# Seven of 44 one-hot matrices move from VectorE to ScalarE, and two table loads to ScalarE's DMA queue

## The chip, the cores and the metric

The kernel runs on one core of a Trainium2 chip. The metric is the device time of one execution in microseconds (us); lower is better.

## What is computed

The reference is the interaction part and the top of a recommendation model, for a batch of 512 samples. Each sample has 26 integer ids. Id f selects a row of 128 floats from table f. With the sample's dense vector these are 27 vectors; all 351 dot products of two different ones, followed by the dense vector itself, go through three layers.

```
e = stack([tbl_f[ids[:, f]] for f in range(26)], axis=1)      # 512 x 26 x 128
c = concatenate([e, r_dense_x[:, None, :]], axis=1)           # 512 x 27 x 128
z = einsum('bfd,bgd->bfg', c, c)[:, upper triangle]           # 512 x 351
h = concatenate([z, r_dense_x], axis=1)                       # 512 x 479
h = maximum(h @ W_top1 + b_top1, 0)                           # 479 -> 512
h = maximum(h @ W_top2 + b_top2, 0)                           # 512 -> 256
y = h @ W_top3                                                # 256 -> 1
```

## The kernel before

**Two ways to fetch rows.** Sixteen fields (among them all with 12,500 rows or more) are gathered by 64 indirect DMAs that GpSimd (POOL) issues, four tiles of 128 samples by sixteen fields (line 254). The other ten (`LOOK_FIELDS`), whose tables have 1000 or 1250 rows, are loaded whole and looked up by matmul: TensorE (PE) multiplies a chunk of 128 table rows by a one-hot matrix, whose entry is 1 where a sample's id is that row's number. Tables are taken in five couples j = 0 to 4 (tables 2j and 2j+1). A table of a couple has `STEPS` = 8, 8, 8, 10, 10 chunks, so there are 44 steps q, numbered through all couples (`STEP0` = 0, 8, 16, 24, 34, 44).

**One step.** VectorE (DVE) makes the one-hot of a step for both tables of the couple at once, 128 x 1024 (`make_hot`, line 470): it compares `ids_wide`, the ids of the couple broadcast to all partitions, with a column of row numbers. `onehot` is a ring of `RING` = 7 such buffers; a buffer is made anew only when the step that used it is done (`step_used`). PE then runs four matmuls of 512 columns (line 275): for each of the two tables the chunk's `high` part and its `low` part. The two parts exist because the matmul reads a reduced float: ScalarE (ACT) rounds a whole table to `high` (`make_high`, line 545), and DVE makes `low` = table - high (`make_low`, line 460). Couple 0 begins with four high chunks of either table and then their low chunks (`HEAD_STEPS` = 4).

**Order of the work.** Every engine has a hand-written order. ACT: `make_high` of tables 0 to 3, `save_look(0)` (copy of couple 0's result out of PSUM, after its last step), tables 4 and 5, `save_x`, `save_look(1)`, tables 6 and 7, `save_look(2)`, tables 8 and 9, `save_look(3)`, then the copies of the transposed gathered rows (`save_turn`). DVE: four one-hots, `low` 0 and 1, four one-hots, and for each later couple `low` 2j, one one-hot, `low` 2j+1, the rest of its one-hots. PE: some matmuls on zeros that warm it (line 372 and `CODE_SHIFT` = 9 more on line 377), couple 0, the transposes of x, couples 1 to 4 (in couple 4 the transposes of four groups of gathered rows are mixed in, after every second of the first eight steps, each waiting for the copy of the group two before it), and then gram, packing and layers for the four tiles. In the last tile, between `gram(3, 1)` and the transposes of the packed pairs, `keep_clock(3)` (line 443) runs three matmuls on zeros while DVE packs.

**Loads.** SyncE (SP) issues the other loads from one queue, in this order: `ids_rows`, wide 0, tables 0 and 1, wide 1, tables 2 and 3, x, tables 4 and 5, wide 2, table 6, wide 3, tables 7 and 8, wide 4, table 9, weights (`wide` is `ids_wide`, 512 KB each; a table is 512 KB or 640 KB). `ids_wide` has two buffers: wide j waits until all one-hots of couple j-2 are made (line 204). Tables share an arena with earlier ones: table 6 waits for step 8 to be used, tables 7 and 8 for 16, table 9 for 24 (line 211).

Of the kernel before, what the change touches and what calls it, by code (L numbers as in the profile page):

```python
# [8 lines left out]
ALU = mybir.AluOpType  # L9
ACT = mybir.ActivationFunctionType  # L10

P = 128
# [23 lines left out]
COUPLES = NL // 2  # L36
STEPS = [CHUNKS[2 * j] for j in range(COUPLES)]
STEP0 = [sum(STEPS[:j]) for j in range(COUPLES + 1)]
RING = 7
WIDE_HELD = 2  # L40
HEAD_STEPS = 4
CODE_SHIFT = 9
assert all(CHUNKS[2 * j] == CHUNKS[2 * j + 1] for j in range(COUPLES))


# [65 lines left out]
def build(nc, ids_gather, ids_look, x, tables, looks, w1, b1, w2, b2, w3, out):  # L111
    with ExitStack() as ctx:
# [6 lines left out]
        ident = sb("ident", [P, P])  # L119
        zeros = sb("zeros", [P, P])  # L120
        row_ids = sb("row_ids", [P, len(CHUNK_KINDS), MAX_CHUNKS])
        ids_rows = sb("ids_rows", [P, TILES * NG], I32)
        ids_wide = sb("ids_wide", [P, WIDE_HELD, 2 * BATCH], I32)

# [2 lines left out]
        low = sb("low", [P, ARENA, D], F32R)  # L127
        high = sb("high", [P, ARENA, D], F32R)
        onehot = sb("onehot", [P, RING, 2 * BATCH], F32R)
        rows = sb("rows", [P, TILES * NG, D])  # L130
        x_rows = sb("x_rows", [P, TILES, D])
        dense = sb("dense", [P, BATCH])
# [25 lines left out]
        blank = sem("blank")  # L158
        consts_ready = sem("consts_ready")
        zeros_ready = sem("zeros_ready")  # L160
        high_ready = sem("high_ready")
        low_ready = sem("low_ready")
        hot_ready = sem("hot_ready")
        step_used = sem("step_used")
        look_saved = sem("look_saved")
        last_look_saved = sem("last_look_saved")
# [33 lines left out]
        def _(sp):  # L200
            def wide_dma(j):
                if j >= WIDE_HELD:

                    sp.wait_ge(hot_ready, STEP0[j - WIDE_HELD + 1])
                sp.dma_start(ids_wide[:, j % WIDE_HELD, :],
                             ids_look[j * 2 * BATCH:(j + 1) * 2 * BATCH].rearrange("(o n) -> o n", o=1)
                             .to_broadcast([P, 2 * BATCH])).then_inc(wide_landed[j], 16)
# [6 lines left out]

            sp.dma_start(ids_rows[:], ids_gather).then_inc(ids_landed, 16)
            wide_dma(0)
            table_dma(0)
            table_dma(1)
            wide_dma(1)
            table_dma(2)  # L220
            table_dma(3)
# [38 lines left out]
        def _(pe):  # L260
            def look_up(j):
# [6 lines left out]
                for f, name, k in order:  # L268
                    i = 2 * j + f
                    if f == 0 and name == "high":  # L270
                        pe.wait_ge(hot_ready, STEP0[j] + k + 1)
                    if k == 0:
                        pe.wait_ge(high_ready if name == "high" else low_ready, i + 1)
                    weights = part(high if name == "high" else low, i)[:, k, :]
                    mm = nc.tensor.matmul(look_ps[:, j % 2 * 2 + f, :], weights,  # L275
                                          onehot[:, (STEP0[j] + k) % RING, f * BATCH:(f + 1) * BATCH],
                                          start=(name == "high" and k == 0),
                                          stop=(name == "low" and k == STEPS[j] - 1))
                    if f == 1 and name == "low":
                        mm.then_inc(step_used, 1)  # L280
                    if j == COUPLES - 1 and f == 1 and name == "low" and k % 2 == 1 and k < 2 * NGROUPS:
                        turn(0, k // 2)
# [157 lines left out]
            turn(3, 3)  # L440
            gram(3, 0)
            gram(3, 1)
            keep_clock(3)
            turn_pairs(3, 0)
            turn_pairs(3, 1)
            layer1_pairs(3, 0)
# [8 lines left out]
        def _(dve):  # L455
# [7 lines left out]
            def make_hot(j, k):  # L463
                if k == 0:
                    dve.wait_ge(wide_landed[j], 16)
                q = STEP0[j] + k
                if q >= RING:

                    dve.wait_ge(step_used, q - RING + 1)
                nc.vector.tensor_scalar(onehot[:, q % RING, :], ids_wide[:, j % WIDE_HELD, :],  # L470
                                        row_ids[:, kind(j), k:k + 1], None, ALU.is_equal).then_inc(hot_ready, 1)

            def pack(t):
                dve.wait_ge(gram_done, t + 1)
# [38 lines left out]
            nc.vector.memset(zeros[:], 0.0).then_inc(zeros_ready, 1)  # L513
            nc.vector.memset(pairs[:, PAIRS:], 0.0)
            dve.wait_ge(consts_ready, len(CHUNK_KINDS))
            for k in range(HEAD_STEPS):
                make_hot(0, k)
            make_low(0)
            make_low(1)
            for k in range(HEAD_STEPS, STEPS[0]):  # L520
                make_hot(0, k)
            for j in range(1, COUPLES):
                make_low(2 * j)
                make_hot(j, 0)
                make_low(2 * j + 1)
                for k in range(1, STEPS[j]):
                    make_hot(j, k)
            dve.wait_ge(step_used, STEP0[COUPLES])
            copy(vecs[:, :, NL - 1, :], look_ps[:, (COUPLES - 1) % 2 * 2 + 1, :].rearrange("p (b o) -> p b o", o=2)
# [9 lines left out]
        def _(act):  # L539
            copy = nc.scalar.copy  # L540

            def make_high(i):
                act.wait_ge(table_landed[i], 16)

                copy(part(high, i), part(table, i)).then_inc(high_ready, 1)  # L545

            def save_look(j):
                act.wait_ge(step_used, STEP0[j + 1])
# [37 lines left out]
                copy(y[:, t * P:(t + 1) * P], look_ps[0:1, 0, P:2 * P]).then_inc(y_saved, 1)  # L586


            act.wait_ge(zeros_ready, 1)
            nc.scalar.activation(y[:, 0:P], zeros[0:1, :], ACT.Relu)  # L590
            make_high(0)
            make_high(1)
            make_high(2)
            make_high(3)
            save_look(0)
            make_high(4)
            make_high(5)
            save_x()
            save_look(1)
            make_high(6)  # L600
            make_high(7)
            save_look(2)
            make_high(8)
            make_high(9)
            save_look(3)
            save_turn(0, 0)
            save_turn(0, 1)
            save_turn(0, 2)
            save_turn(0, 3)
# [76 lines left out]
```

## Time and profile before

| | us |
|---|---|
| median of 3 runs | 109.38 |
| the three runs | 109.36, 109.38, 111.06 |
| the profiled execution's own time | 111.06 |
| its span, first to last instruction | 109.2 |
| PE busy | 99.5 |
| DVE busy | 57.2 |
| ACT busy | 34.6 |
| POOL busy | 68.6 |

The span is the time between the first and the last instruction of the profiled execution; its own time is 1.9 us longer. The profiled execution is the slowest of the three.

### The profile page before, as it was taken

Reading aid. Unit: us, or ns where it says so; the run is one execution under the profiler, and the core shown is the slowest. Engines: PE = TensorE matmul, PEld = TensorE weight load, DVE = VectorE, ACT = ScalarE, POOL = GpSimd, SP = SyncE. Lnnn points to the kernel's source line nnn. Section 1 sums busy time; section 2 is a strip of 40 time slices with the busy share of each in tenths; the row PEclk is TensorE's granted clock in tenths of the full one; section 3 lists DMA queues with packets and bytes.
Section 4 is the critical chain, followed back from the end, with each engine's and each line's share of the span. In section 5 each row is a group of like instructions: output and inputs, shape, how many; then the busy total and the mean of one; then the engine's idle time right before and its main releaser. Section 6 shows DMA issues by size and latency. Waiting matters only on the chain.

```text
span 109.2 us, 3405 instructions
## 1 busy us (share of the span) xinstructions
PE 99.5 (91%) x1532; PEld 84.6 (77%) x1532; DVE 57.2 (52%) x113; ACT 34.6 (32%) x59; POOL 68.6 (63%) x72
## 2 busy tenths in 40 slices
PE   6995999999998999999899699999999899756992
PEld 6993888887875887888688599879987798655980
DVE  0069999999999999970200731071204530061130
ACT  5016336708416043222520520153412244201022
POOL 3778777777787787777776777777777760000000
PEclk9999999999999999999999999999999999997699
DMA  2999999656968992112212112212122111000000
GB/s 57 194 381 395 364 388 370 245 186 211 376 228 245 392 305 59 48 54 62 59 53 56 48 50 75 56 48 54 48 75 56 50 48 30 0 6 6 0 0 4
DMA packets 6001, 14.68 MB, mean 134 GB/s; under 512 B 1889, under 2 KB 2913, under 8 KB 5858
## 3 DMA queue, kind: packets, MB, share of 16 engines
q1 hardware_dynamic: 3938, 10.26, 27.1%
q0 software_dynamic: 2048, 4.20, 13.4%
q8 instruction: 12, 0.20, 0.7%
q14 instruction: 3, 0.02, 0.1%
HBM read 14.45 MB, written 0.00 MB: 132 GB/s over the span
## 4 chain that ended last, share of the span: by engine, by line
PE 49%; DVE 36%; DMA 7%; ACT 3%; issue 2%; SPq 1%; DVEq 0%
DVE onehot L470 19%; PE gram_ps L310 13%; PE look_ps L341 11%; DVE low L460 10%; PE look_ps L275 8%; PE look_ps L351 7%; DMA table<-tbl_dram 7%; PE turn_ps L296 5%; DVE dots L478 4%; DVE pairs L492 3%; PE look_ps L321 2%; PE look_ps L333 2%; ACT high L545 1%; PE look_ps L360 1%; ACT vecs L554 1%
## 5 line engine op out<-in xcount | busy, mean ns | idle before, releaser
L254 POOL DMA_INDIRECT rows<-tbl_dram,ids_rows x64 | 67.7, 1058 | 20.4 <-issue 19.2
L275 PE MATMUL look_ps<-onehot,high 128*128 128x512 f32 x88 | 33.7, 401 | 1.4 <-ACT high L545 1.2
L275 PE MATMUL look_ps<-onehot,low 128*128 128x512 f32 x88 | 32.9, 392 | 0.1
L470 DVE TENSOR_SCALAR onehot<-ids_wide,row_ids 128x1024 fp32r<-128x1024 int32 x44 | 30.0, 742 | 5.4 <-DMA ids_wide<-ids_look_dram 5.4
L275 PEld LDWEIGHTS look_ps<-onehot,high 128*128 128x128 f32 x88 | 16.3, 188 | 6.0 <-DVE onehot L470 2.2
L275 PEld LDWEIGHTS look_ps<-onehot,low 128*128 128x128 f32 x88 | 16.5, 188 | 3.8 <-DVE low L460 0.6
L478 DVE STREAM_TRANSPOSE dots<-gram_ps 128x352 f32<-128x352 f32 (+2 forms) x12 | 5.6, 466 | 19.8 <-PE gram_ps L310 19.8
L545 ACT CAST high<-table 128x1024 fp32r<-128x1024 f32 (+1 forms) x10 | 11.3, 1138 | 14.7 <-DMA table<-tbl_dram 14.7
L565 ACT COPY vecs<-turn_ps 128x512 f32<-128x512 f32 x16 | 9.4, 594 | 15.1 <-PE turn_ps L296 15.1
L310 PE MATMUL gram_ps<-vecs 128*27 128x27 f32 x1024 | 12.8, 195 | 1.5 <-ACT vecs L565 0.7
L341 PE MATMUL look_ps<-pairs_t,w_sb 128*128 128x128 f32 x96 | 13.5, 297 | 0.2 <-ACT pairs_t L571 0.2
L310 PEld LDWEIGHTS gram_ps<-vecs 128*27 128x27 f32 x1024 | 10.8, 108 | 3.8 <-ACT vecs L565 0.9
L341 PEld LDWEIGHTS look_ps<-pairs_t,w_sb 128*128 128x128 f32 x96 | 13.0, 214 | 0.5 <-ACT pairs_t L571 0.5
L460 DVE TENSOR_TENSOR low<-table,high 128x1024 fp32r<-128x1024 f32 (+1 forms) x10 | 13.2, 1319 | 0.2 <-ACT high L545 0.2
L296 PE MATMUL turn_ps<-ident,rows 128*128 128x128 f32 x64 | 9.7, 277 | 0.0
L351 PE MATMUL look_ps<-h,w_sb 128*128 128x128 f32 x64 | 8.3, 281 | 0.0
L296 PEld LDWEIGHTS turn_ps<-ident,rows 128*128 128x128 f32 x64 | 7.4, 140 | 1.2 <-issue 0.4
L351 PEld LDWEIGHTS look_ps<-h,w_sb 128*128 128x128 f32 x64 | 7.6, 191 | 0.3 <-DVE h L505 0.2
L551 ACT COPY vecs<-look_ps 128x1024 f32<-128x1024 f32 x4 | 4.4, 1094 | 10.0 <-PE look_ps L275 10.0
L333 PE MATMUL look_ps<-ident,pairs 128*128 128x128 f32 x12 | 3.6, 313 | 3.4 <-DVE pairs L492 3.4
L576 ACT ACTIVATE h<-look_ps,b_sb 128x128 f32<-128x128 f32 x8 | 2.5, 364 | 10.8 <-PE look_ps L341 10.8
L333 PEld LDWEIGHTS look_ps<-ident,pairs 128*128 128x128 f32 x12 | 1.7, 147 | 4.7 <-DVE pairs L492 4.4
(34 smaller groups left out, 49.6 us busy)
## 6 DMA issues: line engine op xcount, KB each, us to landing
table<-tbl_dram SPq DMA_DIRECT2D x6, 512.0 KB, 9.9
ids_wide<-ids_look_dram SPq DMA_DIRECT2D x5, 512.0 KB, 5.1
table<-tbl_dram SPq DMA_DIRECT2D x4, 640.0 KB, 4.9
rows<-tbl_dram,ids_rows POOLq DMA_INDIRECT x64, 4.3
w_sb<-w_dram SPq DMA_DIRECT2D x1, 1024.0 KB, 9.2
w_sb<-w_dram SPq DMA_DIRECT2D x1, 512.0 KB, 7.8
x_rows<-x_dram SPq DMA_DIRECT2D x1, 256.0 KB, 10.5
ids_rows<-ids_gather_dram SPq DMA_DIRECT2D x1, 32.0 KB, 1.9
```

Of the source, the lines that this page charges most:

```text
L254: nc.gpsimd.indirect_dma_start(rows[:, t * NG + i, :], None, tables[GATHER_FIELDS[i]], bass.IndirectOffsetOnAxis(ap=ids_rows[:, t * NG + i ...
L275: mm = nc.tensor.matmul(look_ps[:, j % 2 * 2 + f, :], weights, onehot[:, (STEP0[j] + k) % RING, f * BATCH:(f + 1) * BATCH], start=(name == ...
L296: mm = nc.tensor.transpose(turn_ps[:, n % 2, i * P:(i + 1) * P], rows[:, t * NG + g * GROUP + i, :], ident[:])
L310: mm = nc.tensor.matmul(gram_ps[32 * j:32 * j + SLOTS, b, q * SLOTS:(q + 1) * SLOTS], v, v, start=True, stop=True)
L333: nc.tensor.transpose(turned_pairs(c), pairs[:, c * P:(c + 1) * P], ident[:]).then_inc(pairs_turned, 1)
L341: mm = nc.tensor.matmul(h1_cols(n), w1_sb[:, c, n * P:(n + 1) * P], pairs_t[:, c, :], start=False, stop=(c == PAIR_CHUNKS - 1), skip_group ...
L351: mm = nc.tensor.matmul(look_ps[:, m, 0:P], w2_sb[:, n, m * P:(m + 1) * P], h1[:, n, :], start=(n == 0), stop=(n == N1 - 1))
L460: nc.vector.tensor_tensor(part(low, i), part(table, i), part(high, i).bitcast(F32), ALU.subtract).then_inc(low_ready, 1)
L470: nc.vector.tensor_scalar(onehot[:, q % RING, :], ids_wide[:, j % WIDE_HELD, :], row_ids[:, kind(j), k:k + 1], None, ALU.is_equal).then_in ...
L478: nc.vector.transpose(dots[:, first:first + count, :], products[:, first:first + count]).then_inc(dots_ready, 1)
L545: copy(part(high, i), part(table, i)).then_inc(high_ready, 1)
L565: copy(tile_vecs(t, slice(s, s + GROUP)), turn_ps[:, n % 2, :].rearrange("p (s b o) -> p b s o", s=GROUP, o=2)).then_inc(turn_saved, 1)
```

## The change

Of each couple the last one or two steps' one-hots (`ACT_STEPS` = 1, 1, 1, 2, 2, in all seven of 44) are made by ACT in two activations: |id - row| into a new buffer `apart`, then relu(1 - that). The second waits for the first, and the first waits for the second of the one-hot before. `minus_ids`, the negated row numbers, are made by two small DVE instructions ahead of the one-hots. The semaphore `hot_ready` is split into `hot_dve` and `hot_act`; PE and the reloads of `ids_wide` wait accordingly. Where ACT's new work stands in its order is seen in the diff. The ring shrinks from 7 to 6. Tables 0 and 1 are issued from ACT's own queue ahead of its other work, no longer by SP between wide 0 and wide 1. `CODE_SHIFT` goes from 9 to 11, and the last `keep_clock` from 3 to 4.

```diff
-RING = 7
+ACT_STEPS = [1, 1, 1, 2, 2]
+DVE_STEPS = [STEPS[j] - ACT_STEPS[j] for j in range(COUPLES)]
+DVE_STEP0 = [sum(DVE_STEPS[:j]) for j in range(COUPLES + 1)]
+ACT_STEP0 = [sum(ACT_STEPS[:j]) for j in range(COUPLES + 1)]
+RING = 6
-CODE_SHIFT = 9
+CODE_SHIFT = 11
...
                 if j >= WIDE_HELD:
-                    sp.wait_ge(hot_ready, STEP0[j - WIDE_HELD + 1])
+                    sp.wait_ge(hot_dve, DVE_STEP0[j - WIDE_HELD + 1])
+                    sp.wait_ge(hot_act, ACT_STEP0[j - WIDE_HELD + 1])
...
             wide_dma(0)
-            table_dma(0)
-            table_dma(1)
             wide_dma(1)
...
                     if f == 0 and name == "high":
-                        pe.wait_ge(hot_ready, STEP0[j] + k + 1)
+                        if k < DVE_STEPS[j]:
+                            pe.wait_ge(hot_dve, DVE_STEP0[j] + k + 1)
+                        else:
+                            pe.wait_ge(hot_act, ACT_STEP0[j] + k - DVE_STEPS[j] + 1)
...
-            keep_clock(3)
+            keep_clock(4)
...
+            for n, chunks in enumerate(CHUNK_KINDS):
+                nc.vector.tensor_scalar(minus_ids[:, n, 0:chunks], row_ids[:, n, 0:chunks], -1.0, None, ALU.mult
+                                        ).then_inc(minus_ready, 1)
...
-            for k in range(HEAD_STEPS, STEPS[0]):
+            for k in range(HEAD_STEPS, DVE_STEPS[0]):
                 make_hot(0, k)
...
-                for k in range(1, STEPS[j]):
+                for k in range(1, DVE_STEPS[j]):
                     make_hot(j, k)
...
+            def make_hot(j, n):
+                k = DVE_STEPS[j] + n
+                q = STEP0[j] + k
+                m = ACT_STEP0[j] + n
+                if n == 0:
+                    act.wait_ge(wide_landed[j], 16)
+                if q >= RING:
+                    act.wait_ge(step_used, q - RING + 1)
+                if m > 0:
+
+                    act.wait_ge(hot_act, m)
+
+                nc.scalar.activation(apart[:], ids_wide[:, j % WIDE_HELD, :], ACT.Abs,
+                                     bias=minus_ids[:, kind(j), k:k + 1]).then_inc(apart_ready, 1)
+                act.wait_ge(apart_ready, m + 1)
+                nc.scalar.activation(onehot[:, q % RING, :], apart[:], ACT.Relu, bias=1.0, scale=-1.0
+                                     ).then_inc(hot_act, 1)
+
...
-            act.wait_ge(zeros_ready, 1)
-            nc.scalar.activation(y[:, 0:P], zeros[0:1, :], ACT.Relu)
+            for i in range(2):
+                act.dma_start(part(table, i), looks[i].rearrange("(p k) d -> p k d", p=P)).then_inc(table_landed[i], 16)
+            act.wait_ge(minus_ready, len(CHUNK_KINDS))
+
+            nc.scalar.activation(y[:, 0:MAX_CHUNKS], minus_ids[0:1, 0, 0:1].to_broadcast([1, MAX_CHUNKS]), ACT.Abs)
             make_high(0)
             make_high(1)
             make_high(2)
             make_high(3)
+            make_hot(0, 0)
             save_look(0)
             make_high(4)
             make_high(5)
+            make_hot(1, 0)
             save_x()
             save_look(1)
             make_high(6)
             make_high(7)
+            make_hot(2, 0)
             save_look(2)
             make_high(8)
+            make_hot(3, 0)
             make_high(9)
+            make_hot(3, 1)
             save_look(3)
+            make_hot(4, 0)
             save_turn(0, 0)
+            make_hot(4, 1)
             save_turn(0, 1)
```

## Rows read from the trace of the kernel before

**Rows 1.** The page: DMA busy tenths in 40 slices of 2.73 us; chain that ended last

```profile
DMA  2999999656968992112212112212122111000000
...
DVE onehot L470 19%; PE gram_ps L310 13%; PE look_ps L341 11%; DVE low L460 10%; PE look_ps L275 8%; PE look_ps L351 7%; DMA table<-tbl_dram 7%; PE turn_ps L296 5%; DVE dots L478 4%; DVE pairs L492 3%; PE look_ps L321 2%; PE look_ps L333 2%
```

**Rows 2.** Timeline of PE in couple 0 and ahead of it

```profile
4.60 3.57 PE L377 MATMUL gram_ps<-zeros 128*128 128x108 f32 x18
...
9.02 1.16 PE L275 MATMUL look_ps<-onehot,high 128*128 128x512 f32 x4 [0.85 <-ACT high L545]
...
15.41 0.39 PE L275 MATMUL look_ps<-onehot,low 128*128 128x512 f32 x1
...
16.77 0.40 PE L275 MATMUL look_ps<-onehot,low 128*128 128x512 f32 x1
```

**Rows 3.** Timeline of SP's queue: start, us, line, what, count

```profile
14.40 0.33 SPq L205 DMA_DIRECT2D ids_wide<-ids_look_dram  x1
17.20 0.33 SPq L212 DMA_DIRECT2D table<-tbl_dram  x1
...
24.93 0.80 SPq L212 DMA_DIRECT2D table<-tbl_dram  x2
29.59 0.33 SPq L205 DMA_DIRECT2D ids_wide<-ids_look_dram  x1
32.30 0.33 SPq L212 DMA_DIRECT2D table<-tbl_dram  x1
```

**Rows 4.** Timeline of ACT, in brackets its idle time before and what ended it

```profile
0.74 1.28 ACT L590 ACT_TABLE_LOAD   x1 [0.74 <-PEq L675]
...
9.40 1.05 ACT L545 CAST high<-table 128x1024 fp32r<-128x1024 f32 x1 [0.53 <-DMA table<-tbl_dram]
...
14.38 1.05 ACT L545 CAST high<-table 128x1024 fp32r<-128x1024 f32 x1 [0.86 <-DMA table<-tbl_dram]
...
18.19 2.00 ACT L545 CAST high<-table 128x1024 fp32r<-128x1024 f32 x2
...
28.79 1.27 ACT L545 CAST high<-table 128x1280 fp32r<-128x1280 f32 x1 [1.61 <-DMA table<-tbl_dram]
...
38.73 1.27 ACT L545 CAST high<-table 128x1280 fp32r<-128x1280 f32 x1 [4.19 <-DMA table<-tbl_dram]
42.24 1.09 ACT L551 COPY vecs<-look_ps 128x1024 f32<-128x1024 f32 x1 [2.25 <-PE look_ps L275]
...
53.57 0.64 ACT L554 COPY vecs<-look_ps 128x512 f32<-128x512 f32 x1 [1.27 <-PE look_ps L275]
```

**Rows 5.** The chain that ended last in order of time: start, us, what

```profile
44.37 0.44 PE turn_ps L296 x4
```

**Rows 6.** Groups of ACT by form: busy us, mean ns, idle before

```profile
L576 ACT ACTIVATE h<-look_ps,b_sb 128x128 f32<-128x128 f32 x8 | 2.5, 364 | 10.8 <-PE look_ps L341 10.8
L571 ACT COPY pairs_t<-look_ps 128x128 f32<-128x128 f32 x8 | 2.0, 266 | 7.1 <-PE look_ps L333 7.1
```

**Rows 7.** Timeline of DVE: the first one-hots

```profile
6.40 2.74 DVE L470 TENSOR_SCALAR onehot<-ids_wide,row_ids 128x1024 fp32r<-128x1024 int32 x4 [5.36 <-DMA ids_wide<-ids_look_dram]
```

**Rows 8.** The page: DMA issues, KB of each, us to landing

```profile
table<-tbl_dram SPq DMA_DIRECT2D x4, 640.0 KB, 4.9
```

**Rows 9.** Timeline of PE in the last tile

```profile
92.43 0.66 PE L296 MATMUL turn_ps<-ident,rows 128*128 128x128 f32 x4
...
96.25 0.93 PE L366 MATMUL look_ps<-zeros 128*128 128x128 f32 x6
99.09 0.44 PE L333 MATMUL look_ps<-ident,pairs 128*128 128x128 f32 x2 [1.90 <-DVE pairs L492]
```

**Rows 10.** Windows of core 0: busy of each engine, granted PE clock, DMA share

```profile
99.00:103.00 4.00, 3.66 (x17) 3.46 (x18) 0.29 (x1) 0.43 (x2) 0.00 (x0) 0.59 0.01 4
```

**Rows 11.** Timeline of POOL: the last gather

```profile
88.84 0.94 POOL L254 DMA_INDIRECT rows<-tbl_dram,ids_rows  x1 [0.30 <-issue]
```

**Rows 12.** The tile of gathered rows: landings of its 64 DMAs

```profile
DMA to landing us min/median/max: 2.4/4.3/7.1
```

More of the change, by code:

```diff
@@ L121, in build @@
         row_ids = sb("row_ids", [P, len(CHUNK_KINDS), MAX_CHUNKS])
+        minus_ids = sb("minus_ids", [P, len(CHUNK_KINDS), MAX_CHUNKS])
         ids_rows = sb("ids_rows", [P, TILES * NG], I32)
@@ L129, in build @@
         onehot = sb("onehot", [P, RING, 2 * BATCH], F32R)
+        apart = sb("apart", [P, 2 * BATCH])
         rows = sb("rows", [P, TILES * NG, D])
@@ L160, in build @@
         zeros_ready = sem("zeros_ready")
+        minus_ready = sem("minus_ready")
         high_ready = sem("high_ready")
         low_ready = sem("low_ready")
-        hot_ready = sem("hot_ready")
+        hot_dve = sem("hot_dve")
+        hot_act = sem("hot_act")
+        apart_ready = sem("apart_ready")
         step_used = sem("step_used")
@@ L470, in make_hot @@
                 nc.vector.tensor_scalar(onehot[:, q % RING, :], ids_wide[:, j % WIDE_HELD, :],
-                                        row_ids[:, kind(j), k:k + 1], None, ALU.is_equal).then_inc(hot_ready, 1)
+                                        row_ids[:, kind(j), k:k + 1], None, ALU.is_equal).then_inc(hot_dve, 1)
             def pack(t):
```

## The prediction, made before the change was run

> **What bounds the kernel now.** I read the chain that ended last first: its DVE entries (19, 10, 4 and 3%) make 36%, and the largest of all is the one-hots, 19% of 109.2 us [rows 1]. That looks as if VectorE were the limit of the lookups, and a change that takes 7 of 44 one-hots from it as if it must pay. The reader is to see in the timelines how thin that limit is. Four matmuls of one step are issued 0.907 us apart: six starts lie between 15.41 and 16.77, so 0.227 each [rows 2]. The end of each couple can be read from what its last step releases: SP's table loads at 17.20, 24.93 and 32.30 (steps 8, 16, 24 used) [rows 3], ACT's copy at 42.24 (step 34) and at 53.57 (step 44) [rows 4]. Call these T8 to T44. The intervals are 7.73, 7.37, 9.94 and 11.33 us. PE's own work in them is 8 x 0.907 + 0.45 for four transposes = 7.70; 7.25; 10 x 0.907 = 9.07; and 9.07 + 4 x 0.45 = 10.87. (A group of four transposes takes 0.44 to 0.45 [rows 5].) So all stalls after T8 sum to 0.03 + 0.12 + 0.87 + 0.46 = 1.5 us. That is everything a relieved DVE can give there. Ahead of T8 PE starts lookups at 9.02 and spends 8.2 us on 7.25 us of work; those waits end with ACT's casts, and the casts wait for tables, not for DVE [rows 2, 4].
>
> **Price of one ACT one-hot.** The trace has no Abs and no one-hot on ACT. A cast of 1024 columns takes 1.05, two in a row 2.00 [rows 4]. An activation with a bias column takes 364 ns on 128 columns where a copy takes 266, so about 0.1 more [rows 6]. Two of 1.15 plus the wait of the second for the first: 2.4. Ends: 2.0 (two casts back to back) and 2.7. DVE takes 0.69 for the same matrix (2.74 for four [rows 7]), but its seven are off its list, 4.8 us. Seven pairs are 17 us of ACT, which has the room on average. What counts is where they stand: each waits behind a `make_high` that waits for a table, and PE waits for the pair.
>
> **Couple 0.** `make_hot(0, 0)` follows the cast of table 3, which starts when that table lands, 14.38 [rows 4]. The bytes ahead of table 3 remain the same; two queues that begin together may save some of the ramp, and I take 0.7 us (ends 0 and 1.6, the issue time of the two tables and a bit). Cast ends 14.75, one-hot 17.15, then one step of 0.91: T8 = 18.1, 0.9 later than before. If nothing is saved it is 18.8; if 1.6 is saved and the pair is short, 17.2. The worst is 19.2, with table 1 late too (rival 2).
>
> **Couple 1.** ACT copies couple 0's result, casts 4 and 5 and has step 15's matrix by about 23.5; PE wants it at T8 + 6.8 = 24.9. No stall: T16 = T8 + 7.75 = 25.85.
>
> **Couple 2.** Table 7 is issued at T16 and its cast began at 28.79, 3.86 us later [rows 3, 4]; the 1.27 of the cast and 2.4 give the matrix of step 23 at T16 + 7.5. PE wants it at T16 + 6.4. So it stalls 1.1 us, and T24 = T16 + 8.5 = 34.35, where T24 was T16 + 7.37. In the kernel before the same late table cost nothing, since nothing of couple 2 stood behind it. Ends: 8.1 and 8.9.
>
> **Couple 3.** Table 9 is issued at T24; its cast began at 38.73, 6.43 us after 32.30 [rows 3, 4]. The median landing of such loads is 4.9 [rows 8], so I take 5.7. But wide 4 now waits for ACT's matrix of step 23, so it is issued about 1 us ahead of table 9 instead of 2.7 (29.59 [rows 3]), on the same queue. The one-hot of step 33 comes after that cast: 5.7 + 1.27 + 2.4 + 1.0 for its own step gives T34 = T24 + 10.4 = 44.75 (was 9.94). Shortest, 9.4, by ACT's own list: the copy 1.1, cast 8, the pair of step 32 that may begin at T24 + 2.7, cast 9, a pair, a step. Longest 12.5, by table 9 at 6.43 and wide 4's 512 KB ahead of it.
>
> **Couple 4.** DVE's waits of 0.46 us go. Against that, with a ring of 6 ACT's pair of step 42 begins only after step 37, T34 + 3.2, and both pairs stand between the copies of the turned groups; the fourth group waits for the second one's copy at about T34 + 9.2 where it is due at 8.6. 10.87 + 0.6: T44 = T34 + 11.4 = 56.2 (ends 10.9 and 11.8).
>
> **Smaller parts.** Two more warm-up matmuls: 3.57/9 x 2 = 0.8 us, so PE is free at 8.97 instead of 8.17; its first lookup was at 9.02 [rows 2], so nothing is lost as long as table 0 is not much earlier. They also shift where PE's code crosses its blocks; I take 0, ends -0.5 and +0.5. The negated row numbers lie ahead of 6.40, where DVE is idle [rows 7]. The fourth `keep_clock` matmul takes 0.3, inside PE's wait of 1.90 ahead of 99.09 [rows 9]: free. Wide 2 is issued some 3 us later than 14.40 [rows 3], lands by 22.5 (4.9 for the larger tables [rows 8]), and DVE wants it at about 23.5. The gathers are POOL's and stay.
>
> **Sum.** 56.2 - 53.6 = +2.6 us, and all that follows the lookups on PE moves by that. Against the profiled execution's own 111.06 that is 113.7. But that execution has something the other two seem not to have: from 99 to 103 PE's granted clock is 0.59 on average [rows 10], a fall from the 2.4 to the 1.2 GHz level, after the idle stretch of 1.90 us [rows 9]. It costs (1 - 0.59) x 4.0 = 1.6 us, and 111.06 - 109.38 is 1.7. So the forecast for the median is 109.38 + 2.6 = 112.0. All short ends together give 53.4, -0.2 us; all long ones 19.2 + 7.8 + 8.9 + 12.5 + 11.8 = 60.2, +6.6, which won't coincide; half of the way up from the middle is +4.6.
>
> **The rivals.**
> 1. *DVE's relief pays.* The short ends hold: tables come earlier than in this trace and ACT's pairs hide. For it: ACT is busy 34.6 of 109.2 us and DVE carries the chain. Against: the seven pairs stand behind late tables. It is capped at both ends: by the 1.5 us of stalls, and by the gathers. The last is issued at 88.84, the shortest landing is 2.4 [rows 11, 12], so its rows are there at 91.2 at the earliest; PE transposes them at 92.43 [rows 9]. Anything gained above 1.2 us is given back there. Time 108.2 to 109.4, say 108.6.
> 2. *Tables 0 and 1 gain nothing on a queue of their own, or lose.* The DMA engines are busy nine tenths or more from 2.7 to 19 us [rows 1], whoever issues. Wide 1, formerly behind table 1, is now beside it, and wide 0 beside table 0. Tables 0 and 1 led to casts 1.58 us apart (9.40, less the idle 0.53 and a cast of 1.05 before it [rows 4]), so table 1 as fourth of four instead of third of four lands up to 1.5 later, the head of couple 0 with it, and T8 is 19.2: 113.1. The Trainium skill, page "DMA: Bandwidth & Descriptors", section "Issuing engines are not separate DMA queues", says that DMAs started by SP, ACT or GpSimd run on the same 16 engines and interleave, and that issuing from several only saves issue time. By that rule the sum would lose the 0.7 us that I credit to table 3, less the issue time, and come out near 112.6.
> 3. *Activation tables alternate.* If Copy, Abs and Relu didn't share a table, each of 7 pairs would take at least one more load of 1.28 us [rows 4] and the stalls of couples 0, 2 and 3 would grow by at least 1.28 each: 116 or more. The trace shows one load for all of Copy and Relu, and none of Abs. The Trainium skill, page "ScalarE: Activation LUTs", section "Table sets: the hidden batching unit", says that relu, copy, identity and abs are in every set; by that it doesn't happen.
> 4. *The clock falls elsewhere.* PE now has stalls of 1 to 1.5 us in the lookups. Should its clock fall after one as it fell after 1.90 us, 1.6 us more: 113.6. The fourth `keep_clock` could also save a fall in the tail, but the median has none to save.
>
> **Chances.** The forecast (stalls of about 1 us each in couples 0, 2 and 3) 0.55; rival 1 0.22; rival 2 0.12; rival 4 0.09; rival 3 0.02. Two per cent, which is about what a measurement of this kernel can tell from no change, is 2.2 us or 111.57. The forecast's middle lies 0.4 above that, so a third of it falls below: slower by over 2%: 0.37 + 0.1 + 0.08 + 0.02, rounded to 0.55; within 2%: 0.42, with nearly all of rival 1; faster by over 2% would need more than both caps allow: 0.03. The range goes from 108.9 to 114.2; the forecast's own is 110.8 to 113.4.
>
> **What would show it.** Right: PE idle about 1 us ahead of steps 7, 23 and 33, ended by ACT's one-hot; pairs of 2.4 us; ACT's cast of table 7 still 3.9 us after T16; no idle on DVE's account. Wrong: T8 at or below 17.2 (the queues bring table 3 earlier); pairs near 2.0; table 9 landing 4 us after T24. The prediction fails in sign if the casts of tables 3 and 9 come over 1.5 us earlier relative to PE than in this trace.

## The result, and the profile after

| | before | after |
|---|---|---|
| median of 6 runs | 109.69 us | 115.22 us |
| lowest, highest | 109.36, 111.25 | 114.31, 119.03 |
| ratio | | 1.048, 95% interval 1.041 to 1.056 |
| profiled execution: span | 109.2 us | 113.6 us |
| DVE busy, ACT busy | 57.2, 34.6 us | 53.2, 49.1 us |

Some executions of either kernel take 1.5% or more longer than its fastest, mostly at a lower granted clock, and the ratios here and below leave them out. The change makes the kernel 4.8% slower, some 5.3 us. I had forecast slower, but by 2.6 us, and 115.2 lies above the range (108.9 to 114.2).

The chain that ended last, by engine and then by line, shows that DVE's share fell from 36% to 5% [rows 1]. PE's own work, loads and ACT's new line pair took its place:

```profile
PE 68%; DMA 10%; ACT 8%; issue 6%; DVE 5%; SPq 0%; DVEq 0%
PE look_ps L286 27%; PE gram_ps L321 12%; PE look_ps L352 10%; PE look_ps L362 7%; DMA ids_wide<-ids_look_dram 6%; PE turn_ps L307 5%; DMA table<-tbl_dram 4%; PE look_ps L332 3%; ACT apart L573 3%; ACT onehot L576 3%; DVE onehot L481 2%; DV
```

ACT's timeline gives the ends of the couples (the copies of L583 and L586), as [rows 3, 4] did for before:

```profile
7.79 1.05 ACT L559 CAST high<-table 128x1024 fp32r<-128x1024 f32 x1 [2.06 <-DMA table<-tbl_dram]
...
12.37 1.05 ACT L559 CAST high<-table 128x1024 fp32r<-128x1024 f32 x1 [0.37 <-DMA table<-tbl_dram]
15.31 1.15 ACT L573 ACTIVATE apart<-ids_wide,minus_ids 128x1024 f32<-128x1024 int32 x1 [1.89 <-PE look_ps L286]
16.50 1.06 ACT L576 ACTIVATE onehot<-apart 128x1024 fp32r<-128x1024 f32 x1
19.35 1.10 ACT L583 COPY vecs<-look_ps 128x1024 f32<-128x1024 f32 x1 [1.79 <-PE look_ps L286]
...
27.06 1.10 ACT L583 COPY vecs<-look_ps 128x1024 f32<-128x1024 f32 x1 [1.55 <-PE look_ps L286]
...
32.04 1.26 ACT L559 CAST high<-table 128x1280 fp32r<-128x1280 f32 x1 [2.73 <-DMA table<-tbl_dram]
33.21 1.14 ACT L573 ACTIVATE apart<-ids_wide,minus_ids 128x1024 f32<-128x1024 int32 x1
34.38 1.06 ACT L576 ACTIVATE onehot<-apart 128x1024 fp32r<-128x1024 f32 x1
37.60 1.07 ACT L583 COPY vecs<-look_ps 128x1024 f32<-128x1024 f32 x1 [2.17 <-PE look_ps L286]
...
41.07 1.16 ACT L573 ACTIVATE apart<-ids_wide,minus_ids 128x1024 f32<-128x1024 int32 x1 [1.25 <-issue]
...
43.22 1.25 ACT L559 CAST high<-table 128x1280 fp32r<-128x1280 f32 x1
...
47.91 1.10 ACT L583 COPY vecs<-look_ps 128x1024 f32<-128x1024 f32 x1 [1.29 <-PE look_ps L286]
...
59.08 0.63 ACT L586 COPY vecs<-look_ps 128x512 f32<-128x512 f32 x1 [1.24 <-PE look_ps L286]
```

| | before | forecast | after | one-hots alone (below) |
|---|---|---|---|---|
| T8 | 17.20 | 18.1 | 19.35 | 18.85 |
| couple 1 | 7.73 | 7.75 | 7.71 | 7.72 |
| couple 2 | 7.37 | 8.5 | 10.54 | 9.33 |
| couple 3 | 9.94 | 10.4 | 10.31 | 11.62 |
| couple 4 | 11.33 | 11.4 | 11.17 | 11.19 |
| T44 | 53.57 | 56.2 | 59.08 | 58.71 |

The lookups end 5.5 us later. PE's timeline of after shows where:

```profile
8.84 0.50 PE L286 MATMUL look_ps<-onehot,high 128*128 128x512 f32 x1 [1.57 <-DVE onehot L481]
...
12.56 3.11 PE L286 MATMUL look_ps<-onehot,low 128*128 128x512 f32 x8
15.51 0.39 PE L286 MATMUL look_ps<-onehot,high 128*128 128x512 f32 x1
...
35.49 0.80 PE L286 MATMUL look_ps<-onehot,high 128*128 128x512 f32 x1 [2.12 <-ACT onehot L576]
...
46.67 0.50 PE L286 MATMUL look_ps<-onehot,high 128*128 128x512 f32 x1 [0.25 <-ACT onehot L576]
```

Two things are to be seen here. Step 23 (35.49) waits 2.12 us for ACT's one-hot, step 33 (46.67) 0.25. But there is no wait ahead of step 7: its one-hot is ready at 17.56, and PE gets to it later than that. The head is late for another reason. DVE's first one-hots start at 8.03 instead of 6.40 [rows 7], and the first gather at 5.11 instead of 2.89, both behind loads:

```profile
8.03 2.75 DVE L481 TENSOR_SCALAR onehot<-ids_wide,row_ids 128x1024 fp32r<-128x1024 int32 x4 [6.68 <-DMA ids_wide<-ids_look_dram]
```

```profile
5.11 1.10 POOL L262 DMA_INDIRECT rows<-tbl_dram,ids_rows  x1 [3.44 <-DMA ids_rows<-ids_gather_dram]
```

And PE's clock falls to its lower level, 1.2 GHz, twice where it had not fallen before: in couple 0 and right after the wait ahead of step 23. The windows give busy time of each engine, then the granted clock:

```profile
12.00:13.00 1.00, 1.00 (x4) 0.71 (x4) 1.00 (x2) 0.63 (x2) 1.00 (x1) 0.50 1.07 362
...
35.40:37.00 1.60, 1.51 (x4) 1.22 (x5) 1.60 (x4) 0.04 (x1) 1.26 (x2) 0.50 0.42 95
```

The eight low matmuls of the head take 2.95 us from start to the next start (12.56 to 15.51), where eight at full clock take 1.8: 1.1 us more. From the end of ACT's one-hot at 35.44 to the end of the couple at 37.60 it is 2.16 us, against 1.29 in the run with the one-hots alone (below), whose clock stays up there: 0.9 us more. The low clock goes on to 38.8 and costs another 0.8 us in couple 3. The tail gives 1.1 us back: 54.5 us from T44 to the end of the span, against 55.6. The fall of the clock there, 1.6 us [rows 10], doesn't recur; 0.5 us goes the other way. The clock isn't the whole: the run of the kernel after with a mean clock of 0.999 took 114.31 us, the lowest of all and still 5.0 over the lowest of before, 109.36.

### The profile page after: what moved, and what is told of

Read it like the earlier page. It is cut to its first block, busy times and chain, and to the rows that moved or that the text cites. A ratio compares the mean times of both kernels' runs of the same rounds, so it can differ in the third digit from the quotient of the medians.

```text
span 113.6 us, 3435 instructions
## 1 busy us (share of the span) xinstructions
PE 100.8 (89%) x1538; PEld 84.9 (75%) x1538; DVE 53.2 (47%) x108; ACT 49.1 (43%) x73; POOL 68.6 (60%) x72
## 4 chain that ended last, share of the span: by engine, by line
PE 68%; DMA 10%; ACT 8%; issue 6%; DVE 5%; SPq 0%; DVEq 0%
PE look_ps L286 27%; PE gram_ps L321 12%; PE look_ps L352 10%; PE look_ps L362 7%; DMA ids_wide<-ids_look_dram 6%; PE turn_ps L307 5%; DMA table<-tbl_dram 4%; PE look_ps L332 3%; ACT apart L573 3%; ACT onehot L576 3%; DVE onehot L481 2%; DVE dots L489 2%; PE look_ps L344 1%; PE look_ps L371 1%; PE look_ps L377 1%
## 5 line engine op out<-in xcount | busy, mean ns | idle before, releaser
L286 PE MATMUL look_ps<-onehot,high 128*128 128x512 f32 x88 | 35.6, 421 | 4.4 <-ACT onehot L576 2.4
L286 PE MATMUL look_ps<-onehot,low 128*128 128x512 f32 x88 | 34.5, 415 | 0.0
L481 DVE TENSOR_SCALAR onehot<-ids_wide,row_ids 128x1024 fp32r<-128x1024 int32 x37 | 25.8, 748 | 9.0 <-DMA ids_wide<-ids_look_dram 6.7
L286 PEld LDWEIGHTS look_ps<-onehot,high 128*128 128x128 f32 x88 | 17.1, 197 | 9.7 <-ACT onehot L576 3.2
L286 PEld LDWEIGHTS look_ps<-onehot,low 128*128 128x128 f32 x88 | 18.1, 205 | 3.9
L352 PE MATMUL look_ps<-pairs_t,w_sb 128*128 128x128 f32 x96 | 12.0, 276 | 0.2 <-ACT pairs_t L603 0.2
L352 PEld LDWEIGHTS look_ps<-pairs_t,w_sb 128*128 128x128 f32 x96 | 11.5, 193 | 0.5 <-ACT pairs_t L603 0.5
L573 ACT ACTIVATE apart<-ids_wide,minus_ids 128x1024 f32<-128x1024 int32 x7 | 8.1, 1152 | 5.3 <-PE look_ps L286 4.0
L576 ACT ACTIVATE onehot<-apart 128x1024 fp32r<-128x1024 f32 x7 | 7.4, 1061 | 0.2
L583 ACT COPY vecs<-look_ps 128x1024 f32<-128x1024 f32 x4 | 4.4, 1091 | 6.8 <-PE look_ps L286 6.8
## 6 DMA issues: line engine op xcount, KB each, us to landing
table<-tbl_dram SPq DMA_DIRECT2D x4, 512.0 KB, 10.4
```

Of the source, the lines that this page charges most:

```text
L352: mm = nc.tensor.matmul(h1_cols(n), w1_sb[:, c, n * P:(n + 1) * P], pairs_t[:, c, :], start=False, stop=(c == PAIR_CHUNKS - 1), skip_group ...
L573: nc.scalar.activation(apart[:], ids_wide[:, j % WIDE_HELD, :], ACT.Abs, bias=minus_ids[:, kind(j), k:k + 1]).then_inc(apart_ready, 1)
L576: nc.scalar.activation(onehot[:, q % RING, :], apart[:], ACT.Relu, bias=1.0, scale=-1.0).then_inc(hot_act, 1)
```

## The experiments

**1. The one-hots alone.** The kernel after, without its edits of the queue and the code (called below the base; the edit is shortened here):

```
-CODE_SHIFT = 11, keep_clock(4)
+CODE_SHIFT = 9, keep_clock(3)
-act.dma_start of tables 0 and 1
             wide_dma(0)
+            table_dma(0)
+            table_dma(1)
             wide_dma(1)
```

> The kernel after, with tables 0 and 1 back on SP's queue, CODE_SHIFT 9 and keep_clock(3): only ACT's seven one-hots and the ring of 6 remain. Theory A (the pairs behind late tables cost most): about 3 us slower than before, 112.5, with PE idle 1 to 2 us ahead of step 23, ended by ACT's one-hot. Theory B (the queue costs most, by wide 0 landing 1.6 us later and a fall of the clock in couple 0): within 1 us of before, 109.5 to 110.5.

Four runs took 112.79 to 118.66 us, too far apart for a ratio; the profile decides. PE's idle times in the lookups behind the head are these three, 5.46 us in sum, all ended by ACT's one-hot (steps 7, 23 and 33):

```profile
17.62 0.50 PE L288 MATMUL look_ps<-onehot,high 128*128 128x512 f32 x1 [1.43 <-ACT onehot L578]
...
34.66 0.50 PE L288 MATMUL look_ps<-onehot,high 128*128 128x512 f32 x1 [1.78 <-ACT onehot L578]
...
46.29 0.50 PE L288 MATMUL look_ps<-onehot,high 128*128 128x512 f32 x1 [2.25 <-ACT onehot L578]
```

T44 is 58.71, 5.1 us after that of before, with the clock at its full level all through the lookups. ACT's timeline shows what each pair stood behind, and the end of the lookups:

```profile
14.37 1.06 ACT L561 CAST high<-table 128x1024 fp32r<-128x1024 f32 x1 [0.96 <-DMA table<-tbl_dram]
15.33 1.15 ACT L575 ACTIVATE apart<-ids_wide,minus_ids 128x1024 f32<-128x1024 int32 x1
...
31.20 1.27 ACT L561 CAST high<-table 128x1280 fp32r<-128x1280 f32 x1 [2.39 <-DMA table<-tbl_dram]
32.38 1.14 ACT L575 ACTIVATE apart<-ids_wide,minus_ids 128x1024 f32<-128x1024 int32 x1
...
42.84 1.26 ACT L561 CAST high<-table 128x1280 fp32r<-128x1280 f32 x1 [1.90 <-DMA table<-tbl_dram]
44.01 1.14 ACT L575 ACTIVATE apart<-ids_wide,minus_ids 128x1024 f32<-128x1024 int32 x1
...
58.71 0.64 ACT L588 COPY vecs<-look_ps 128x512 f32<-128x512 f32 x1 [1.25 <-PE look_ps L288]
```

Theory A stands, with more than it asked for.

**2. The queue alone.** The kernel before with `act.dma_start` of tables 0 and 1 ahead of ACT's work, and those two gone from SP's list.

> The kernel before, with tables 0 and 1 issued from ACT's queue and nothing else. Theory A: within 1 us of before; DVE still starts its one-hots 1.6 us later, but the earlier tables 2 and 3 make some of it up. Theory B: wide 0 lands at 8.0 instead of 6.4 and the whole lookup part moves by 1.6 us or more: 111 to 112, T8 at 18.5 or later.

Ratio 1.012 (1.003 to 1.022): slower, by about 1.3 us, with an interval from 0.3 to 2.4. Theory B's mechanism is there: DVE's first one-hots at 8.12, T8 at 19.48, in this execution with a fall of the clock in the head as in after. Couples 2 and 3 then take 7.25 and 9.65, less than before, as DVE catches up while PE is late. The gathers begin late too:

```profile
5.00 1.10 POOL L252 DMA_INDIRECT rows<-tbl_dram,ids_rows  x1 [3.32 <-DMA ids_rows<-ids_gather_dram]
```

**3. The code's edits alone.** The kernel before with `CODE_SHIFT = 11` and `keep_clock(4)`.

> The kernel before, with CODE_SHIFT 11 and keep_clock(4) and nothing else. Theory C (the last keep_clock matmuls are held by the load of PE's next code block and then stand in front of the pairs' transposes): 0.3 to 0.6 us slower, with PE idle about 2 us ahead of line 366's last matmuls, ended by nothing the profile shows. Rival: no difference, 109.6, the matmuls end inside PE's wait for DVE.

Ratio 1.012 (1.005 to 1.018), 1.3 us. The lookups are as before (T44 53.64). The tail has idle of PE that nothing in the profile ends, and not only where I had expected it, ahead of line 366's last matmuls, but as much inside tile 2's gram, with nothing to hide it:

```profile
59.35 0.45 PE L310 MATMUL gram_ps<-vecs 128*27 128x27 f32 x33 [0.48 <-issue]
...
81.43 0.40 PE L310 MATMUL gram_ps<-vecs 128*27 128x27 f32 x26 [1.50 <-issue]
...
101.92 0.94 PE L366 MATMUL look_ps<-zeros 128*128 128x128 f32 x6 [1.74 <-issue]
```

**4. The order of ACT's list.** The kernel after with three pairs moved:

```
+            make_hot(0, 0)
             make_high(3)
-            make_hot(0, 0)
...
+            make_hot(2, 0)
             make_high(7)
-            make_hot(2, 0)
...
             make_hot(3, 0)
+            make_hot(3, 1)
             make_high(9)
-            make_hot(3, 1)
```

> The kernel after, with ACT's pairs of steps 7, 23 and 33 moved ahead of the casts of tables 3, 7 and 9. Theory A: PE's 2.1 us of idle ahead of step 23 go, and the clock's fall after them: 2 to 3.5 us faster than after, about 111.5. Theory B: the head is as late as before, and only 1 us or less is won, 114.

Ratio to before 1.037 (1.028 to 1.045), where after has 1.048 (1.041 to 1.056): 1.3 us won by the ratios, whose intervals overlap a little, and less than theory A's 2 to 3.5. In the profile couple 2 takes 7.25 and couple 3 9.10, PE's own work and nothing else, and T44 is 54.45, 4.6 us earlier than in after. T8 is 17.99, with DVE's one-hots as late as in after but no fall of the clock in the head. Couple 4 takes 12.30 (+1.1), as table 9's cast now stands behind two pairs and its low part comes late. Much of what the lookups win is not seen in the time. In the profile the tail is 1.9 us longer than in after: PE idle of 0.91 us in it that nothing ends, and a fall of the clock to its lower level from 100.9 to 104 that after doesn't have.

**5. After without the code's edits.**

> The kernel after, with CODE_SHIFT 9 and keep_clock(3) as before. Theory C, as the run with only these two edits showed it (PE's code blocks end at unlucky instructions): 1.3 to 1.7 us faster than after, about 113.2, with no PE idle of over 0.3 us in the tail that ends with nothing the profile shows. Rival (the idle is hidden by other waits in this kernel): within 0.5 us of after.

Ratio 1.055 (1.043 to 1.066): no gain, the rival. Couples 7.71, 9.54, 11.34, 11.19 from T8 = 19.22. The tail takes 53.7 us against 54.5 in after. PE waits 2.00 us ahead of step 23 (after: 2.12) and 1.97 ahead of step 33 (after: 0.25), and its clock falls once, in the head, and not in couples 2 and 3; T44 is 59.00, as in after. The code's edits cost 1.3 us in the kernel before and nothing that can be seen in this one.

**6 and 7. The two code edits apart.** The kernel before with `CODE_SHIFT = 11` only, and with `keep_clock(4)` only.

> The kernel before with CODE_SHIFT 11 only. Theory C1 (the shift of the code does it): idle of about 0.5 and 1.5 us inside the grams of tiles 0 and 2 as with both edits, 1 us or more slower than before, 110.7. Theory C2 (only the matmuls of the last keep_clock, held and then in front of the transposes, cost): no slower than 0.3 us.

> The kernel before with keep_clock(4) only. Theory C1: no difference from before, 109.6, since all code up to the last tile stands where it stood. Theory C2: 0.5 us slower or more.

The shift alone took 109.73 to 112.67 in four runs, no ratio; its profile has the idle of tile 2's gram again:

```profile
81.04 0.39 PE L310 MATMUL gram_ps<-vecs 128*27 128x27 f32 x26 [1.83 <-issue]
```

The fourth matmul of zeros alone: 1.004 (1.000 to 1.009), at most 1 us. It too shows 1.63 us of such idle ahead of its matmuls, but inside PE's wait for DVE. So between these two edits the long idle in tile 2's gram goes with the shift, as C1 has it. But the shift is not what it takes: experiment 10, with `CODE_SHIFT` at 9 and PE's code as in the kernel before, has 1.74 us of it, and after, with 11, has none of it. What the shift costs in time is left to the ratio of both.

**8. Three one-hots.** The base with `ACT_STEPS = [0, 1, 1, 1, 0]` and `make_hot(2, 0)` ahead of `make_high(7)`.

> The kernel after without the queue's and the code's edits, with only three one-hots on ACT (steps 15, 23 and 32), each ahead of the cast that waits for a late table. Theory A (it is the place of the pairs that costs, and DVE's relief is worth the small stalls of couples 2 to 4): the couples end at the intervals 7.7, 7.25, 9.1 and 10.9 us, 1 to 1.4 us less than before in sum, T8 at 17.2; time 0 to 1.2 us below before, as the gathers allow. Rival (any work on ACT or a ring of 6 costs): slower than before by 1 us.

Ratio 1.000 (0.994 to 1.007). Couples 7.71, 7.26, 9.66, 10.98: 0.8 us less than before in sum. T8 was 18.33 in the profiled execution, with a fall of the clock from 9.3 us on. So the couples gained less than expected, and it didn't reach the time.

**9. The ring alone.** The kernel before with `RING = 6`.

> The kernel before with the ring of 6 instead of 7. Theory D (DVE never gets six steps ahead in couples 1 to 4, so the ring costs nothing): within 0.3 us of before, couples' intervals 7.7, 7.4, 9.9, 11.3. Rival (the shorter ring is part of what the change costs): 0.5 us slower or more, with DVE waiting for PE's steps and PE then for one-hots.

Ratio 1.000 (0.992 to 1.008), couples 7.74, 7.39, 9.96, 11.30. The ring costs nothing here.

**10. Another load on ACT's queue.** The kernel before with wide 0 issued by ACT, tables by SP.

> The kernel before with wide 0 issued from ACT's queue instead of SP's, and the tables left on SP's. Theory B (what stands on the other queue beside the load shares the DMA engines with it): wide 0 starts 0.5 us earlier but now runs beside ids_rows and table 0; it lands at 5 to 6, table 0 no earlier than 7.3, ids_rows 1 us or more later than 2.6 and the gathers with it; T8 16.9 to 17.3, time the same as before. Rival (it is the number of bytes issued early that counts, not the sharing): ids_rows stays at 2.6, wide 0 lands at 5.8, everything 0.5 us earlier.

T8 is 16.27, 0.9 us earlier than before, and T44 53.11. Yet the ratio is 1.011 (0.993 to 1.029), no gain. `ids_rows`, first on SP's queue and 32 KB small, now lands some 3.5 us later, the gathers begin at 6.34, and in the last tile PE waits for rows. Around this wait PE also stands idle twice with nothing that ends it:

```profile
6.34 1.37 POOL L253 DMA_INDIRECT rows<-tbl_dram,ids_rows  x1 [4.67 <-DMA ids_rows<-ids_gather_dram]
```

```profile
80.50 0.37 PE L309 MATMUL gram_ps<-vecs 128*27 128x27 f32 x22 [1.74 <-issue]
...
94.75 0.63 PE L295 MATMUL turn_ps<-ident,rows 128*128 128x128 f32 x4 [0.79 <-DMA rows<-tbl_dram,ids_rows]
...
98.20 1.23 PE L309 MATMUL gram_ps<-vecs 128*27 128x27 f32 x122 [0.80 <-issue]
```

PE transposes the last rows at 94.75, where it did so at 92.43 before [rows 9]. The prediction's cap by the gathers is seen at work here, since the idle ahead of 80.50 only shortens the wait for the rows; the 0.80 us behind it come on top. Theory B is shown for the small load. The rest came as neither theory has it whole: wide 0 landed 0.4 us and table 0 some 0.6 us earlier than before, and T8 lies below theory B's 16.9.

**11. One one-hot alone.** The base with `ACT_STEPS = [0, 0, 1, 0, 0]`, in the change's place.

> The kernel after without the queue's and the code's edits and with one one-hot alone on ACT, that of step 23, behind the cast of table 7 as in the change (ring of 6, negated row numbers). Theory A (cast of the late table, pair, step, one after the other): couple 2 takes the landing of table 7 + 1.27 + 2.25 + 0.95, so 8.4 us if table 7 lands 3.9 after its issue and 9.4 if it lands 4.9; couple 3 at most 9.9; time 1 to 2 us slower than before. Rival (only the sum of all seven pairs matters): couple 2 at 7.4, time as before.

```profile
28.79 1.27 ACT L562 CAST high<-table 128x1280 fp32r<-128x1280 f32 x1 [1.66 <-DMA table<-tbl_dram]
29.97 1.15 ACT L576 ACTIVATE apart<-ids_wide,minus_ids 128x1024 f32<-128x1024 int32 x1
31.15 1.06 ACT L579 ACTIVATE onehot<-apart 128x1024 fp32r<-128x1024 f32 x1
33.49 1.10 ACT L586 COPY vecs<-look_ps 128x1024 f32<-128x1024 f32 x1 [1.29 <-PE look_ps L289]
```

From T16 = 24.89 to the cast 3.90, to the end of the pair 7.3, to the couple's end 8.60: theory A's sum, within 0.2 us, while table 7 lands as early as before. Of the 1.2 us that couple 2 loses, couple 3 gives 0.9 back (9.07 instead of 9.94), couple 4 takes 0.3 more (11.64), and T44 is 54.20, 0.6 later than before; the ratio is 1.001 (0.994 to 1.009), not the 1 to 2 us that I expected.

**12. PE late, without ACT's one-hots.** The kernel before with `CODE_SHIFT = 19`.

> The kernel before with CODE_SHIFT 19, so that PE starts its lookups some 3 us later and T16 comes at about 27 as in the kernel after; one look at the landing of table 7, the time is of no interest. Theory E (table 7 lands later after its issue when it is issued later against the gathers, whatever engine makes the one-hots): its cast starts 4.6 to 4.9 us after T16, not 3.9. Rival (it lands later because ACT's one-hots hold back wide 3 and wide 2 on SP's queue): 3.9 us, as before.

PE came only 0.4 us later than before (T16 25.32), so this tests a smaller shift than planned. The cast of table 7 starts 4.16 us after its issue:

```profile
29.47 1.27 ACT L545 CAST high<-table 128x1280 fp32r<-128x1280 f32 x1 [1.92 <-DMA table<-tbl_dram]
```

Together with the others, as issue and time from there to a cast that waited for the table: 24.66 3.91 (ring), 24.89 3.90 (step 23), 24.93 3.86 (before), 25.31 4.16, 26.04 4.94 (three one-hots), 26.56 4.64 (one-hots alone), 26.93 4.86 (without code's edits), 27.06 4.98 (after), 27.20 4.91 (queue alone, no one-hot on ACT). Up to 25.31 it is 3.9 to 4.2, from 26.04 on 4.6 to 5.0, and the last of the list makes no one-hot on ACT: the rival falls. The one outlier, 24.28 4.55, is the kernel whose gathers began 3.5 us late. That fits a load that meets the gathers at another point of their course, but no run moved the gathers alone, so that cause is only argued. For table 9 the issue time decides nothing of the kind: issued at 32.30 (before), 32.37 (experiment 3) and 32.37 (experiment 14), its cast starts 6.43, 4.31 and 7.07 us later, each time after a wait for the load.

**13. The same work in other places.** The base with all seven pairs, three of them moved as in experiment 4.

> The kernel after without the queue's and the code's edits, with all seven one-hots on ACT, but those of steps 7, 23 and 33 moved ahead of the casts of tables 3, 7 and 9. The same work as in the run with the one-hots alone, in another place. Theory A (place, not work): T8 17.2 to 17.6, couple 2 7.3, couple 3 9.1, couple 4 about 12 as table 9's parts are now late; lookups end 4 us earlier than with the one-hots in the change's places, time within 1 us of before. Rival (the 17 us of ACT work are too much wherever they stand): 2 us or more slower than before.

Ratio 1.005 (1.000 to 1.010): 0.5 us. T8 17.14, couples 8.01, 7.25, 9.08, 12.29, T44 53.77. Against experiment 1 the lookups end 4.9 us earlier, and nothing but the place of three pairs differs. Here ACT makes step 7's one-hot in the time in which it would else wait for table 3:

```profile
12.35 1.05 ACT L561 CAST high<-table 128x1024 fp32r<-128x1024 f32 x1 [1.98 <-DMA table<-tbl_dram]
13.32 1.14 ACT L575 ACTIVATE apart<-ids_wide,minus_ids 128x1024 f32<-128x1024 int32 x1
14.49 1.06 ACT L578 ACTIVATE onehot<-apart 128x1024 fp32r<-128x1024 f32 x1
15.46 1.03 ACT L561 CAST high<-table 128x1024 fp32r<-128x1024 f32 x1
...
53.77 0.63 ACT L588 COPY vecs<-look_ps 128x512 f32<-128x512 f32 x1 [1.25 <-PE look_ps L288]
```

The time says the same: the longest of the ten runs took 111.97 us, the shortest of experiment 1's four 112.79. And this kernel differs from that of experiment 4 by the edits of the queue and the code alone, with ratios of 1.005 and 1.037: once the waits for ACT are gone, these two edits cost 3% together.

**14. Four one-hots.** The base with `ACT_STEPS = [1, 1, 1, 1, 0]`, the pairs of steps 7 and 23 ahead of their casts.

> The kernel after without the queue's and the code's edits, with four one-hots on ACT (steps 7, 15, 23 and 32), each ahead of the cast of the late table: the best placing that the runs point to. Theory A (place decides, DVE's relief is worth the stalls of couples 2 to 4): T8 17.1, couples 7.8, 7.25, 9.2 and 10.9, lookups end at 52.3, 1.2 us before those of the kernel before; the time 0.5 to 1.2 us below before where the gathers allow it. Theory F (the gathers, whose last lands at 90 to 91, set the end): the lookups end earlier but PE waits for rows in the last tile, and the time is that of before within 0.4 us.

Ratio 0.987 (0.977 to 0.998), a gain of 1.4 us with an interval from 0.2 to 2.5: the only version with a ratio clearly below 1, and not shown to be as much as 2%. Couples 8.03, 7.26, 9.09, 11.88; T44 is 53.35, only 0.2 before that of before, as table 9 was late for couple 4 in the profiled execution. PE did not wait for rows in the last tile. What of the gain comes from the lookups the profiled execution can't tell; theory F is not borne out.

## Why the prediction was wrong

The direction was right, and so was the mechanism that the prediction named for couple 2, a pair that inherits the wait of the cast ahead of it. The size was not, and couple 0 was late for another reason than the one given. Experiments 1 and 13 show that the seven one-hots cost by their place behind the casts of late tables and not by their amount, and that DVE's relief is small.

The forecast for T44, 56.2, was 2.9 us short: 1.25 in couple 0 and 2.0 in couple 2, less 0.4 in the other three.

- **What bounds the kernel.** That stalls after T8 sum to 1.5 us held: couples 2 and 3 ran at 7.25 and 9.08 when the pairs were well placed, and couple 4 at 10.98 in experiment 8.
- **Price of the pair.** 2.4 predicted; 15.31 to 17.56 is 2.25. Right within its ends. By the Trainium skill, page "ScalarE: Activation LUTs", section "What ACT_TABLE_LOAD costs", an activation with a pointer for its bias takes about 280 + 0.833 N ns, 1133 for N = 1024. The trace has 1152 for Abs, which agrees within 2%.
- **Couple 0, wrong in kind.** I let ACT's pair set T8 at 18.1. The branch "nothing is saved, 18.8" is what the one-hots alone gave, 18.85. In after, table 3's cast started at 12.37, not at the 13.7 that I took, and PE never waited for the pair. Wide 0 landed 1.6 us late and DVE's head with it; experiment 4, with the same late head and no fall of the clock in it, has T8 at 17.99, so this alone would have come near the forecast by luck. The other 1.4 us to 19.35 are the clock's fall: PE starts the fourth high chunk at 10.83 in after and at 10.86 there, and waits for nothing from then on in either. Rival 2 had the sharing but named the wrong loser. Table 1, which it wanted late, led to a cast at 7.79, 1.6 us earlier; the loads that stayed on SP's queue paid, wide 0 and `ids_rows`. By the Trainium skill, page "DMA: Bandwidth & Descriptors", section "Queues, rings and completion order", every DMA engine takes turns between the queues packet by packet. The landings agree in kind: what stands first on its queue shares with what stands first on the other.
- **Couple 2, the failed step.** The term of table 7, 3.86 us from issue to cast, was taken as a constant from one row. It is 4.98 in after and 4.64 in the one-hots alone. That is 1.1 of the 2.0 us by which this couple was short. The other 0.9 is the clock's fall after the wait, which the sum put at nothing; it stood in rival 4 as something apart, with a chance of 0.09. (The cast and pair were 0.3 shorter than predicted, and the step behind them 0.3 longer even at full clock.)
- **Couple 3, right by luck.** In after 10.31, where 10.4 was forecast. But the forecast had the load of table 9 set it, with a wait of PE of about 1 us ahead of step 33. In after that load had landed before ACT was free: the cast follows step 32's pair at 43.22 without a wait, 5.6 us after its issue, that pair began at 41.07 because PE's steps of couple 3 ran at the low clock at first, and PE waited 0.25. With the one-hots alone the forecast's path is there, and it takes 11.62: the cast comes 6.95 us after the load's issue, where I took 5.7. The kernels with a wait for this load show 4.3 to 7.1, so no single value would have been safe.
- **Couple 4 and what was costed at nothing.** 11.17, where 11.4 was forecast. The ring costs nothing in the kernel before (experiment 9); in after ACT's pair of step 7 waits for it (1.89 ahead of 15.31), but PE doesn't wait behind it. The code's edits, with ends of 0.5 us, cost 1.3 in the kernel before, outside my ends; in after they make no difference that shows.
- **The caps.** The gathers' cap is real (experiment 10), but I put it at a fixed 91.2. It moves with the landing of `ids_rows`, which the queue edit delays by 2.2 us.
- **The range.** All long ends together gave +6.6 us, and I halved the way to them because they would not coincide. The long end of couple 2, 8.9, was itself too short for the 9.33 of the one-hots alone and the 10.54 of after.

The clock is not needed for most of the miss: with the one-hots alone, and no fall in the lookups, T44 is 58.71, and the excess of 2.5 us over the forecast lies in the landings of the tables behind which the pairs stand (T8 +0.75, couple 2 +0.8, couple 3 +1.2).

The shares in the 5.3 us: the one-hots alone account for 5.1 of the 5.5 us by which the lookups end later. In time their share is not measured, as experiment 1 gave no ratio. The queue and the code cost 1.3 us each in the kernel before and 3% together where the pairs are well placed; in after, taking the code's edits out wins nothing. That PE waits for ACT there and so hides them fits this, and is argued. The three are not additive. What stays open is why table 7's load gets longer and table 9's varies, what makes the clock fall in one head and not in another (after, experiments 2, 5 and 8, but not 4), and how much of a given run's time is the clock.

## What to carry to other kernels

An engine that is idle on average may be idle because it waits for loads; work put behind such a wait inherits the wait, the same work put ahead of it fills it. Before moving work, look for the instruction ahead of its new place and for what ends its idle time. A load's time from issue to landing, read once, is no constant, and less so when the change moves its issue: give it the spread of the other loads of its size as ends (3.9 to 7.1 us for 640 KB here). And a small load that starts a long chain (32 KB of ids for 64 gathers) should not be given company on another queue: in experiments 2 and 10 its landing came 2.1 and 3.5 us later.

## What the runs showed of the hardware that I had not expected

- With two 512 KB tables on ACT's queue, a 32 KB load that SP issues first (0.74 us) ended POOL's wait at 5.1 instead of 2.9 us; with wide 0 there, at 6.3.
- PE stood idle for 1.5 to 1.8 us in the middle of a row of 128 small matmuls, ended by nothing in the profile: with eleven warm-up matmuls instead of nine (experiments 3 and 6), but also with nine when another load moved to ACT's queue (1.74, experiment 10). The profile lists 12 packets of instructions with 0.20 MB in all. The Trainium skill, page "Runtime: NRT & Kernel Launch", section "Instruction fetch mechanics", says that code comes in blocks of 256 instructions and that its fetch is hidden by the pace of issue. If this idle is such a fetch, which no run shows, it was not hidden here.
- PE's granted clock fell to half at quite different places (in after from 11.5 to 14.9 and from 35.4 to 38.8 us, before from 99.7 to 103), at a cost of 1.4 to 1.7 us each. In after the second fall came right with the end of an idle stretch of 2.12 us, the first in a head where PE waited for each of four one-hots. Waits of 1.43, 1.78 and 2.25 us in the lookups of experiment 1 were followed by no fall.
